# Last key's value and probability rows padded with 127 zero rows, so that all output products have the 128-row form

**Trace summary.** How to read it: one execution, slowest core, us unless ns; L and a number is a source line. 1 busy time by engine, 2 the same in 40 slices (tenths; PEclk the granted TensorE clock), 3 DMA queues, 4 the chain that set the end, 5 groups by cost and what they waited for, 6 DMA issues and landing times.

```text
span 1456.9 us, 19891 instructions
## 1 busy us (share of the span) xinstructions
PE 1298.2 (89%) x6502; PEld 974.6 (67%) x6503; DVE 935.4 (64%) x1403; ACT 718.7 (49%) x1726; POOL 91.1 (6%) x141
## 2 busy tenths in 40 slices
PE   3899999989999898999956779979999999999980
PEld 1477776767667676766734324368989889898880
DVE  7132348888887987888799951224546546566663
ACT  1244456667576666767654510114445434455550
POOL 4000000000000000000000003000000000000004
PEclk9999999999999999999967789999999999999995
DMA  5010020200202011020131006213636646467646
GB/s 214 13 41 26 15 84 26 82 16 24 84 15 83 24 44 54 13 83 16 59 119 58 1 5 219 65 45 121 201 109 212 213 130 191 130 203 221 207 135 191
DMA packets 153818, 138.14 MB, mean 95 GB/s; under 512 B 25139, under 2 KB 126821, under 8 KB 151589
## 3 DMA queue, kind: packets, MB, share of 16 engines
q1 hardware_dynamic: 150148, 125.22, 27.2%
q0 software_dynamic: 3616, 12.23, 2.4%
HBM read 122.54 MB, written 12.78 MB: 93 GB/s over the span
## 4 chain that ended last, share of the span: by engine, by line
PE 69%; DVE 17%; issue 6%; ACT 5%; DMA 1%; POOL 1%; DVEq 0%; POOLq 0%; SPq 0%; ACTq 0%
PE T L1520 10%; PE K L1520 10%; PE K L1349 9%; PE S L1528 8%; PE K L1341 8%; DVE work L782 3%; PE Y L1386 3%; PE S L1359 3%; DVE work L788 3%; DVE work L763 2%; PE Y L1387 2%; PE Y L1528 2%; PE K L1295 2%; DVE work L776 2%; ACT work L1141 2%
## 5 line engine op out<-in xcount | busy, mean ns | idle before, releaser
L999 DVE TENSOR_TENSOR w_part<-ffn,w_part 128x1536 fp32r<-128x1536 f32 x91 | 159.7, 1756 | 91.0 <-ACT w_part L1247 90.5
L1341 PE MATMUL K<-work 128*128 128x257 f32 x768 | 182.1, 395 | 0.0
L1349 PE MATMUL K<-work 128*128 128x512 f32 x384 | 170.0, 592 | 0.0
L1520 PE MATMUL T<-xgT,w_part 128*128 128x256 f32 (+1 forms) x1056 | 157.3, 299 | 10.3 <-issue 6.9
L1341 PEld LDWEIGHTS K<-work 128*128 128x128 f32 x768 | 148.7, 200 | 24.5 <-ACT work L1104 2.8
L1520 PEld LDWEIGHTS T<-xgT,w_part 128*128 128x128 f32 x1056 | 149.9, 191 | 20.8 <-issue 12.5
L1141 ACT ACTIVATE work<-work 128x124 f32<-128x124 f32 x512 | 151.0, 384 | 25.9 <-DVE work L782 19.3
L1520 PE MATMUL K<-xgT,w_part 128*128 128x256 f32 (+1 forms) x1056 | 155.4, 296 | 0.0
L782 DVE TENSOR_TENSOR_SCAN work<-work 128x2048 f32<-128x2048 f32 x32 | 141.5, 4421 | 14.7 <-ACT work L1141 14.1
L1247 ACT CAST w_part<-ffn 128x1536 fp32r<-128x1536 f32 x91 | 133.9, 1476 | 26.9 <-PE Y L1528 26.7
L1520 PEld LDWEIGHTS K<-xgT,w_part 128*128 128x128 f32 x1056 | 146.1, 190 | 0.0
(11 more groups left out here) (193 smaller groups left out, 1742.2 us busy)
## 6 DMA issues: line engine op xcount, KB each, us to landing
ffn<-in_L_ffn_Wg SPq DMA_DIRECT2D x91, 256.0 KB, 2.9
ffn<-in_L_ffn_Wu SPq DMA_DIRECT2D x91, 256.0 KB, 3.2
ffn<-in_L_ffn_Wd SPq DMA_DIRECT2D x91, 256.0 KB, 3.6
work<-bc_scratch SPq DMA_DIRECT2D x16, 1024.0 KB, 4.7
work<-in_ctx SPq DMA_DIRECT2D x32, 384.0 KB, 3.2
ffn<-slot_rows SPq DMA_DIRECT2D x9, 768.0 KB, 4.5
slot_outs<-y_out SPq DMA_DIRECT2D x8, 512.0 KB, 3.5
x_sb<-in_x SPq DMA_DIRECT2D x2, 1024.0 KB, 7.8
```

Of the source, the lines that this page charges most:

```text
L999: dve.tensor_tensor(w_part[:, c % WS, 1, :, :], w_raw[:, c % WS, :, :], w_part[:, c % WS, 0, :, :], ALU.subtract).then_inc(w_low, 1)
L1341: ins = mm(KV[m % 2][:, 0:N], k_w_sb[:, c, m * P:(m + 1) * P], ctxT[:, p, c, 0:N], start=(c == 0), stop=(c == CB - 1))
L1349: ins = mm(KV[n % 2][:, :], ctxT[:, p, c, n * P:(n + 1) * P], v_w_sb[:, c, :], start=(c == 0), stop=(c == CB - 1))
L1520: ins = mm(dst[c % 2][:, 0:width], w_part[:, c % WS, a, i, k * P:(k + 1) * P], xgT[:, b, k, 0:width], start=(k == 0 and a + b == 0), stop= ...
```

**Starting point.**

- median of 3 runs: 1458.68 us (1458.05 to 1463.01)
- profiled execution, its own time: 1458.7 us
- its span: 1456.9 us
- PE busy: 1298.2 us (89%)
- DVE busy: 935.4 us (64%)
- ACT busy: 718.7 us (49%)
- POOL busy: 91.1 us (6%)
- chain that ended last: PE 69%, DVE 17%, issue 6%, ACT 5%

**Reference program.**

```python
q = (xn @ q_w + q_b).reshape(B, T, H, dh)      # B 32, T 32, H 16, dh 32
k = (xfn @ k_w + k_b).reshape(B, N, H, dh)     # N 257
v = (xfn @ v_w + v_b).reshape(B, N, H, dh)
att = jnp.einsum('bthd,bnhd->btnh', q, k) / np.float32(np.sqrt(dh))
w = jax.nn.softmax(att, axis=2)
y = jnp.einsum('btnh,bnhd->bthd', w, v).reshape(B, T, D)
```

**Modification.** The two buffers of the last key get all 128 partitions in place of one. They are set to zero once by the GpSimd engine (POOL) at the start, and only their row 0 is written after that, as before. The third product of each sum then takes all 128 rows, 127 of which are zero on both sides. Two waits see to it that the zeros are there first.

```diff
-        last_row = take(2, D, rows=1)
-        last_probT = take(2, D, rows=1)
+        last_row = take(2, D)
+        last_probT = take(2, D)
...
+        pad_zero = sem("pad_zero")
...
             sp.wait_ge(diag_zero, 1)
+            sp.wait_ge(pad_zero, 1)
...
             pool.memset(q_diag[:, :, :, :, :], 0.0).then_inc(diag_zero, 1)
+            pool.memset(last_row, 0.0).then_inc(pad_zero, 1)
+            pool.memset(last_probT, 0.0).then_inc(pad_zero, 1)
...
             act.wait_ge(over_zeroed, 16)
+            act.wait_ge(pad_zero, 2)
...
-                    ins = mm(Y0[:, cols], last_row[0:1, p, cols], last_probT[0:1, p, cols], start=False, stop=True)
+                    ins = mm(Y0[:, cols], last_row[:, p, cols], last_probT[:, p, cols], start=False, stop=True)
```

**Estimate beforehand.** PE was taken to set the pace in the attention until DVE takes over. From 1458.7 us, 31 us of PE's saving came off and 1 us for the memsets was added: 1429 us, range 1412 to 1443 us.

**After the run.** Faster: a run takes 1.3% less time than it did.

| | before | after |
|---|---|---|
| median | 1458.61 us | 1440.88 us |
| lowest and highest | 1458.05 to 1463.01 | 1440.02 to 1441.88 |
| ratio, 95% interval | | 0.9872 (0.9852 to 0.9893) |
| span of the profiled execution | 1456.9 us | 1438.2 us |

The change saves 17.7 us (1.3%): inside the range, 2 us from its upper end, and three fifths of the forecast gain of 30 us.

What follows compares the result with a forecast made beforehand.

Steps and rivals of the forecast that it cites:

- A saving of 1.4 us a batch on PE: Output products: 24 instructions of one form need 2.7 us in place of 4.11 us, 46 us over 32 batches.
- PE sets the pace until DVE takes over, with DVE's free time as the room: Attention: PE is busy 284 of 300 us, DVE has 44 us free and goes from 85% to about 92%.
- The size of the transfer: Attention steps to the end of the kernel: about two thirds of PE's 46 us taken as real, 31 us.
- The rival that the prediction named: Attention step: a loop through DVE and ACT closes it, all 46 us given back, 1460 us; chance 0.06 for within 0.5%.
- At most 2 us at the start, taken as 1 us: Kernel start: POOL zeroes two buffers, 0.95 us each, ahead of the identity and weight loads; 1 us added.

Runs made afterwards that it cites:

- The relief of DVE: Kernels before and after the change, each with scan and state-reading product over 8 of 16 states: 1414.54 us without the change, 1378.46 us with it.

**Why the prediction was right on the direction and the size of PE's saving, and wrong on how much reaches the end.**

**The main cause.** Putting 127 zero rows under the last key's rows removes eight changes between the one-row and the 128-row form per batch, and PE's output products take 2.68 us in place of 4.11 us. A step in which PE sets the pace is 1.50 us shorter. That would be 46.5 us over the 31 steps from the first output products to the last, and 19.2 us was measured. The kernel becomes 17.7 us faster and not more, because the steady steps, in groups of four once the scan has joined the attention, are closed by other rounds as soon as PE's work is a little shorter: in three of the four by a round through DVE and ACT (maxima of the scores, exponentials, scan), in the fourth by DVE's chain ahead of the normalised context. The output products are in neither. A group goes from 87.08 to 85.66 us where four times 1.50 us was to be had.

**A saving of 1.4 us a batch on PE: right.** 24 instructions of one form at 0.112 us each were forecast as 2.7 us, and 2.68 us was measured. That the cost lies in the change of form and not in the one-row product was shown apart: with all products kept and only their order altered, so that four changes a batch are left in place of eight, a step took 17.54 us in place of 18.26 us and the kernel 1449.77 us. The weight loads show where the time goes. This is the timeline of PE's weight loads before the change:

```profile
430.94 0.52 PEld L1386 LDWEIGHTS Y<-work 128*128 128x128 f32 x4
431.58 0.29 PEld L1387 LDWEIGHTS Y<-work 1*128 1x128 f32 x2
431.99 0.52 PEld L1386 LDWEIGHTS Y<-work 128*128 128x128 f32 x4
```

Four loads of one form start 0.11 us apart, the last at 431.26; the first of the other form starts only at 431.58, and the same happens on the way back (431.69 to 431.99). About 0.2 us is lost at each border, and the loads themselves are as long in either form (184 ns with one row, 192 ns with 128). By the Trainium skill, page "TensorE: Matmul & The Clock Gate", section "LDWEIGHTS (loading the stationary operand)", a weight load goes by its columns and not by its rows; the trace agrees with these 184 and 192 ns, so padding to 128 rows costs next to nothing there.

**PE sets the pace until DVE takes over, with DVE's free time as the room: the step that failed.** The prediction saw 44 of 300 us free on DVE, forecast that DVE would go from 85% to 92% busy, and took two thirds of PE's saving to reach the end, about 1 us a step. DVE's free time was no measure of that room. The room in a step is what PE's own work takes beyond the other round of that step, and it was measured. PE's own work shows where half of the scan's state is left out of DVE's work, without and with the change; the other round shows where the last key's products are left out on top of the change, in the group that ran at full clock but for its fourth step:

| steady step | PE's own work, without and with the change | other round | measured, before and after |
|---|---|---|---|
| first to second | 19.09, 17.75 | 19.34 | 19.34, 19.34 |
| second to third | 23.44, 21.94 | 23.31 | 23.44, 23.33 |
| third to fourth | 18.67, 17.18 | 17.37 | 18.67, 17.37 |

Each measured step is the larger of the two, to 0.02 us. So PE did set the pace in two of these three steps before the change, but the other round was only 0.13 us and 1.30 us shorter there, and in the first step it was 0.25 us longer already. With the last key's products left out as well, which shortens PE's work by 0.89 us a batch again, the kernel took 1437.39 us, only 3.5 us less: PE was no longer the limit in the steady steps at all. With half of the scan's state left out of DVE's work, the same change was worth 36.1 us (1414.54 to 1378.46 us) in place of 17.7 us, and three of four steps gave 1.34 to 1.50 us. DVE did not fill up meanwhile: it was busy for 260 of 300 us after the change. It waits within each round, 1.18 us for the second pair of score blocks for one, and those waits are parts of the loop and no room to be filled.

**The two places of the loss.** PE's waits from 200 to 690 us grew from 26.8 to 45.3 us. Of this, 10.4 us is at the scores, for exponentials that ACT makes once DVE has the maxima. The relief of DVE took that wait to 0.4 us. The other 8.1 us comes once a group, ahead of the transposes of the next context: in the fourth step DVE adds the scan's turned output, normalises and prepares the drive of the scan for 5.8 us before it normalises the context, and PE's output products run beside that chain. Ending them 1.4 us earlier only lengthened the wait from 2.96 to 4.3 us. With half of the scan left out it stayed as it was. With the context normalised ahead of that chain as well the wait went, but PE then waited for ACT, and the change was worth 38.3 us, which isn't clear of the 36.1 us without that reordering. What would free this step stays open.

**The size of the transfer.** Two thirds of 46 us was taken to reach the end, a share that no row gave, and 19.2 us, two fifths, did. The rival that the prediction named, that a loop through DVE and ACT closes the step and all is given back, holds for two of four steady steps, and nearly for a third. That the time still fell inside the range is owed to the width of the range and not to this share. The trace of before held a part of it: PE waited 2.96 us for the context in the fourth step and 0.34 us for the exponentials between the first and the second output, and those steps gave nothing. It did not show in PE's waits that the step from second to third, in which PE waited for nothing, would give only 0.11 us. The Trainium skill, page "Perfetto Trace Analysis", section "Identifying the Most-Contended Engine", says that the busy share of PE's matrix products is no good measure of how close PE is to its peak, and has it judged by its FLOPs and by the busy share of the weight loads. The trace of before agrees in so far as PE's 284 busy us of 300 held steps that PE did not close; the weight loads were busy for 209 us of them, less than DVE's 256 us.

**At most 2 us at the start, taken as 1 us: too high.** The two memsets took 0.95 us each, but PE's first transposes began only 0.28 us later (22.21 in place of 21.93 us). In the four profiles without the memsets they began at 21.93 to 22.12 us, in the four with them at 22.21 us, so that the cost is 0.1 to 0.3 us. The first output products began 0.97 us later than before; the rest of that is PE's clock and not the change: a group of value products took 4.46 us in place of 2.76 us, in a stretch (48 to 52 us) with a mean granted clock of 0.67 in place of 1.00, while the query products ahead of it took 1 us less. One of the kernels without the memsets shows the same 4.45 us, and in the pair with half of the scan left out the kernel with the memsets reached its first output products 0.12 us sooner (97.42 and 97.54 us).

**What to carry to other kernels.**

Between matrix products over a few rows and products over 128 rows, count the changes of form and not the rows: here each change cost 0.17 to 0.2 us, and zero rows, or an order with fewer changes, takes it away. Before a saving is carried to the end, find for every step of the steady round the wait that comes back in it: where an engine waits at the same place in each round, its own work is not what closes that step. Here a wait of a third of a microsecond was enough to say so. The reverse does not hold: a step without a wait can be a tenth of a microsecond from the next limit, and a free share of another engine does not say how far. A kernel with a part of the other engine's work left out does. Starts of one recurring instruction, subtracted from each other, show in one column which steps follow an engine and which do not.

**What the runs showed of the hardware beyond that.**

The longer wait once a group is followed by a lower clock. Windows of the kernel after the change, in the stretch behind that wait:

```profile
552.00:555.00 3.00, 2.69 (x10) 2.42 (x11) 3.00 (x2) 0.49 (x2) 0.00 (x0) 0.50 0.00 0
555.00:558.00 3.00, 3.00 (x9) 2.35 (x8) 3.00 (x4) 1.54 (x4) 0.00 (x0) 0.51 0.40 131
```

PE runs at 1.2 GHz there (granted clock 0.50 of 2.4 GHz), after it had stood still for 4.3 us. At the same place of the same group before the change, after a wait of 2.96 us, the window from 564 to 567 us had a granted clock of 0.91 and the next one 0.52. The mean from 200 to 690 us went from 0.97 to 0.96. In this group the lower clock cost nothing: from these transposes to the second pair of score blocks it took 11.92 us in both kernels, for PE's wait for the exponentials at its end was 0.92 us in place of 1.99 us.

A lower clock did cost where no wait stood behind it. With the last key's products left out altogether, PE stood still for 2.58 us ahead of the scores in the step from first to second output. In one group the clock fell after that, and the step took 21.00 us in place of 19.34 us:

```profile
408.00:411.00 3.00, 3.00 (x9) 1.72 (x8) 2.62 (x3) 2.99 (x11) 0.00 (x0) 0.60 0.07 11
```

In the next group the same happened (granted clock 0.56 from 492 to 495 us, a step of 20.73 us), and these are the two groups of that kernel that were longer than after the change, with less work for PE. In the last group the same wait of 2.58 us was followed by the full clock (1.00 from 578 to 587 us), and the step took 19.34 us; what decides between the two isn't shown.
